# Two dense batches and three sorted groups in place of one and four, at the end of a decoder layer

### What does this kernel compute?

```python
x = layernorm(x + sparse_attention(x))        # 8 heads, top 96 keys per query by an indexer
x = layernorm(x + retention(x, ctx))          # 16 heads with a decay mask
x = layernorm(x + ffn(x))

def ffn(x, gate_w, w1, b1, w2, b2):           # 8 experts, 128 -> 512 -> 128
    probs = softmax(x_flat @ gate_w.T)
    topk_probs, topk_idx = top_k(probs, 2)
    hidden = relu(einsum('th,ehf->tef', x_flat, w1) + b1[None])
    all_out = einsum('tef,efh->teh', hidden, w2) + b2[None]
    gathered = take_along_axis(all_out, topk_idx[:, :, None], axis=1)
    return sum(gathered * topk_probs[:, :, None], axis=1)
```

### What does the change do?

The sorted groups become (0, 1), (2, 3) and (4, 5), with 15 tiles each, 45 in all. Batches 6 and 7 are dense, with 8 units each. In step 8, twelve slots and one more hold the third group's tiles, and slots 11.5 to 19 hold batch 6's units 0 to 7 and the first half of unit 8; batch 7's units follow. From the third group's tile 3 on (`ALONE`), tiles use the wider set of PSUM banks that the last group used before. The transposed tokens `x2T`, the gates `gg` and the sums `accd` get one part for each dense batch. Batch 6's norm and store (`dense_end(0)`) stand behind the second matrix of unit 9, batch 7's at the end.

```diff
-GROUPS = tuple((b, most_tiles(b)) for b in ((0,), (1, 2), (3, 4), (5, 6)))
-DENSE = NB - 1
+GROUPS = tuple((b, most_tiles(b)) for b in ((0, 1), (2, 3), (4, 5)))
+SORTED = sum(len(b) for b, _ in GROUPS)
+DENSE = tuple(range(SORTED, NB))
+UNITS = NE * len(DENSE)
...
-ALONE = 3
+LAST = len(GROUPS) - 1
...
-MEAN_LATE = 8
-END_SLOTS = (0, 1, 2, 3, 7, 8, 9, 9.5, 10, 11, 11.5, 12, 13, 13.5, 14, 15, 15.5, 16, 17, 17.5, 18, 19)
+SUM_LATE, MEAN_LATE, NORM_LATE = 3, 5, 6
+END_SLOTS = (0, 1, 2, 3, 4, 5, 6, 7, 8, 9, 9.5, 10, 11)
+DENSE_SLOTS = (11.5, 12, 13, 14, 15, 16, 17, 18, 19)
...
+ALONE = min(k for (step, _), (g, k) in TILE_AT.items() if g == LAST and step == NB)
...
-        hs = qall[:, 1 - DENSE % 2, :].rearrange("p (u f c) -> p u f c", u=2, f=4)
-        accd, gg = xr[:, 1 - DENSE % 2, :, :], sb("gg", [128, 2, NE])
+        hs = qall[:, 0, :].rearrange("p (u f c) -> p u f c", u=2, f=4)
+        accd, gg = [xr[:, n % 2, :, :] for n in DENSE], sb("gg", [128, len(DENSE), 2, NE])
...
+            def unit(e):
+                if e < NE:
+                    dense_first(e)
+                if e >= 1:
+                    dense_second(e - 1)
+                if e == 1:
+                    for n in late:
+                        collect(n)
+                if e == 4:
+                    for n in late:
+                        summed(n)
+                if e == 6:
+                    means(late[0])
+                if e == 7:
+                    normed(late[0])
+                    means(late[1])
+                if e == 8:
+                    normed(late[1])
...
+                    if step == NB:
+                        for at_ in (s, s + 0.5):
+                            if at_ in DENSE_SLOTS:
+                                unit(DENSE_SLOTS.index(at_))
...
-            late = [n for n in range(DENSE) if GROUP_OF[n] == ALONE]
-            for e in range(NE + 1):
-                if e == NE:
-                    normed(late[1])
-                dense(e)
-                if e == 1:
-                    for n in late:
-                        collect(n)
...
-            dense_end()
+            for v in range(NE, UNITS):
+                dense_first(v)
+                if v > NE:
+                    dense_second(v - 1)
+                if v == NE + 2:
+                    dense_end(0)
+            dense_second(UNITS - 1)
+            dense_end(1)
...
-            def load_expert(e):
-
-                t = TILES + e
-                if e < NW:
+            def load_expert(v):
+
+                t = TILES + v
+                if v < NW:
                     sp.wait_ge(t_out.sem, t_out.at(t - NW, 1))
                 else:
-                    sp.wait_ge(e_out.sem, e_out.at(e - NW, 1))
-                sp.dma_start(wt[:, t % NW, :], io["experts"][e]).then_inc(d_wt[t % NW].sem, 16)
+                    sp.wait_ge(e_out.sem, e_out.at(v - NW, 1))
+                sp.dma_start(wt[:, t % NW, :], io["experts"][v % NE]).then_inc(d_wt[t % NW].sem, 16)
...
+            def dense_first(v):
+
+                t = TILES + v
+                pe.wait_ge(d_wt[t % NW].sem, d_wt[t % NW].at(t // NW, 16))
+                for half in range(2):
+                    if v == 0:
+                        pe.wait_ge(t_h.sem, t_h.at(TILES - 1, 1))
                     else:
+                        pe.wait_ge(e_h.sem, e_h.at(v - 1, half + 1))
+                    w = (bH, bG)[half]
+                    for f in range(2):
+                        lo = 256 * half + 128 * f
+                        last = MM(w[:, 256 * f:256 * f + 256], wt[:, t % NW, lo:lo + 128], x2T[:, DENSE[v // NE] % 2, :],
+                                  start=True, stop=True)
+                    last.then_inc(e_first.sem, 1)
...
+            def dense_second(v):
+
+                t = TILES + v
+                pe.wait_ge(e_h.sem, e_h.at(v, 2))
+                if v < 2:
+                    pe.wait_ge(t_out.sem, t_out.at(TILES - 1, 1))
+                else:
+                    pe.wait_ge(e_out.sem, e_out.at(v - 2, 1))
+                for r in range(2):
+                    for f in range(4):
+                        last = MM(bW[v % 2][:, 128 * r:128 * r + 128], hs[:, v % 2, f, 128 * r:128 * r + 128],
+                                  wt[:, t % NW, W2_AT + 128 * f:W2_AT + 128 * f + 128], start=(f == 0), stop=(f == 3))
+                last.then_inc(e_second.sem, 1)
...
-                if i.n == DENSE:
+                if i.n in DENSE:
                     gates(i, k)
+                    dve.sem_inc(own_vd.sem, own_vd.per - od.k)
+                    od.k = own_vd.per
                     return
```

More of the change, by code:

```diff
@@ L51, in most_tiles @@
     return (2 * len(batches) * L + NE * 127) // 128
-GROUPS = tuple((b, most_tiles(b)) for b in ((0,), (1, 2), (3, 4), (5, 6)))
-DENSE = NB - 1
-GROUP_OF = [next(g for g, (b, _) in enumerate(GROUPS) if n in b) for n in range(DENSE)]
+GROUPS = tuple((b, most_tiles(b)) for b in ((0, 1), (2, 3), (4, 5)))
+SORTED = sum(len(b) for b, _ in GROUPS)
+DENSE = tuple(range(SORTED, NB))
+UNITS = NE * len(DENSE)
+GROUP_OF = [next(g for g, (b, _) in enumerate(GROUPS) if n in b) for n in range(SORTED)]
 FIRST_TILE = [sum(n for _, n in GROUPS[:g]) for g in range(len(GROUPS) + 1)]
 TILES = FIRST_TILE[-1]
-ALONE = 3
+LAST = len(GROUPS) - 1
 NX, NW, NO, NG = 4, 4, 3, 2
@@ L80, in plan @@
     gather, first, second, third = {}, {}, {}, {}
-    for n in range(DENSE):
+    for n in range(SORTED):
         g = GROUP_OF[n]
-        if g < ALONE:
+        if g < LAST:
             step, s = ends[g]
-            s += 2 + 4 * (n - GROUPS[g][0][0])
-            for table, late in ((gather, 0), (first, 3), (second, MEAN_LATE), (third, MEAN_LATE + 1)):
+            s += 2 + 2 * (n - GROUPS[g][0][0])
+            for table, late in ((gather, 0), (first, SUM_LATE), (second, MEAN_LATE), (third, NORM_LATE)):
                 table[step + (s + late) // NS, (s + late) % NS] = n
@@ L327, in build @@
         lrow = sb("lrow", [1, len(GROUPS), MOST], I32)
-        x2T = sb("x2T", [128, L])
+        x2T = sb("x2T", [128, 2, L])
         acc = sb("acc", [128, 2, 2, DM])
@@ L419, in build @@
         e_first, e_h, e_second, e_out = (sig(n, k) for n, k in (("e_first", 2), ("e_h", 2), ("e_second", 1), ("e_out", 1)))
[L420 removed]
+        own_ve, r_gate, e_ln = sig("own_ve", 0), sig("r_gate", 1), sig("e_ln", 2)
         t_flip, t_xt, t_first, t_h, t_second, t_out = (
@@ L425, in tile_no, with alone, first_bank, flip_bank @@
             return FIRST_TILE[g] + k
-        def first_bank(g, t):
-            return bH if g < ALONE else (bH, bG)[t % 2]
-        def program(stage_a, stage_b, stage_c, stage_d, tile_list, fetch, tile, collect, summed, means, normed, dense, dense_end):
-            listed = {GROUPS[g][0][-1] + 2: g for g in range(len(GROUPS))}
+        def alone(g, k):
+            return g == LAST and k >= ALONE
+        def first_bank(g, k):
+            return (bH, bG)[(k - ALONE) % 2] if alone(g, k - 1) else bH
+        def flip_bank(g, k):
+            return (bS, bM)[tile_no(g, k) % 2][:, 0:128] if alone(g, k - 2) else bR[:, 128:256]
+        def second_bank(g, k):
+            return bW[tile_no(g, k) % 2] if alone(g, k) else bR
+        def program(stage_a, stage_b, stage_c, stage_d, tile_list, fetch, tile, collect, summed, means, normed, dense_first, dense_second, dense_end):
+            listed = {GROUPS[g][0][-1] + 2: g for g in range(len(GROUPS))}
+            late = [n for n in range(SORTED) if GROUP_OF[n] == LAST]
+            def unit(e):
[16 more added lines that the diff above has]
+                    normed(late[1])
             for step in range(-2, NB + 1):
@@ L638, in tile @@
                         load_weights(g, k + NW - 1)
-                    elif g == ALONE and k + NW - 1 >= n:
+                    elif g == LAST and k + NW - 1 >= n:
                         load_expert(k + NW - 1 - n)
@@ L657, in normed, with dense_end @@
                 sp.dma_start(out[n].rearrange("(t p) d -> p t d", p=128), acc[:, n % 2, :, :]).then_inc(d_out[n % 2].sem, 16)
[L659 to L667, removed]
+            def dense_first(v):
+                if 0 < v and v + NW - 1 < UNITS:
+                    load_expert(v + NW - 1)
+            def dense_second(v):
+                pass
+            def dense_end(d):
+                n = DENSE[d]
+                sp.wait_ge(e_ln.sem, e_ln.at(d, 2))
+                sp.dma_start(out[n].rearrange("(t p) d -> p t d", p=128), accd[d][:, :, :]).then_inc(d_out[n % 2].sem, 16)
+            program(stage_a, stage_b, stage_c, stage_d, tile_list, fetch, tile, collect, summed, means, normed, dense_first, dense_second, dense_end)
             for s_ in d_out:
@@ L849, in normed, with dense_first, dense_second, dense_end @@
                                             ALU.subtract, ALU.mult).then_inc(f_ln.sem, 1)
-            def dense(e):
+            def dense_first(v):
                 pass
-            def dense_end():
```

(108 more changed lines are left out.)

16 lines of the change are left out of this document (3 added, 13 removed).

### Where does the old version spend its time?

How to read it: one execution, slowest core, us unless ns; L and a number is a source line. 1 busy time by engine, 2 the same in 40 slices (tenths; PEclk the granted TensorE clock), 3 DMA queues, 4 the chain that set the end, 5 groups by cost and what they waited for, 6 DMA issues and landing times.

```text
span 727.6 us, 22380 instructions
## 1 busy us (share of the span) xinstructions
PE 594.2 (82%) x8245; PEld 455.3 (63%) x8245; DVE 479.0 (66%) x1743; ACT 365.8 (50%) x1273; POOL 279.6 (38%) x441
## 2 busy tenths in 40 slices
PE   5478969987898999688989997897959995378794
PEld 4255646664577677446776777556746774178784
DVE  1949759868975897588758975776656764124334
ACT  4345636655465766354657664534525553135332
POOL 0406615604920291369312901698130002540062
PEclk9999987998899999867999999877979999579898
DMA  4210190030427330414273334141553340547751
GB/s 156 68 43 21 25 314 18 21 122 19 129 58 237 92 96 22 135 40 127 65 238 124 98 88 161 37 143 36 170 155 96 100 130 19 189 122 223 229 169 50
DMA packets 57251, 79.74 MB, mean 110 GB/s; under 512 B 9200, under 2 KB 45368, under 8 KB 55992
## 3 DMA queue, kind: packets, MB, share of 16 engines
q1 hardware_dynamic: 55352, 74.65, 33.7%
q0 software_dynamic: 1792, 3.67, 1.7%
HBM read 61.69 MB, written 10.32 MB: 99 GB/s over the span
## 4 chain that ended last, share of the span: by engine, by line
PE 37%; issue 11%; POOL 9%; DVE 8%; ACT 7%; another core or an unknown queue 3%; DMA 1%; POOLq 0%; DVEq 0%; ACTq 0%
PE bH L1240 5%; PE bR L1257 4%; PE bG L1029 4%; PE bM L870 4%; ACT qV L1503 3%; PE bS L1048 2%; PE bM L1076 2%; PE bM L1071 2%; PE bW L1257 2%; PE bR L1162 2%; ACT ht L1535 2%; PE bC L1179 1%; POOL gb L805 1%; PE bS L1045 1%
## 5 line engine op out<-in xcount | busy, mean ns | idle before, releaser
L1449 ACT ACTIVATE pp<-pp,nmx 128x224 f32<-128x224 f32 x96 | 46.5, 485 | 91.3 <-DVE nmx L1765 90.2
L1535 ACT ACTIVATE ht<-bH,wt 128x128 f32<-128x128 f32 x192 | 54.7, 370 | 39.9 <-PE bH L1240 38.6
L1772 DVE TENSOR_TENSOR gs<-bG,rank_t 96x512 f32<-96x512 f32 x96 | 65.4, 681 | 12.8 <-PE bG L1029 12.2
L1835 DVE TENSOR_TENSOR sm<-bC,cst 128x512 f32<-128x512 f32 x64 | 43.5, 680 | 39.3 <-PE bC L1179 28.3
L1257 PE MATMUL bR<-wt,ht 128*128 128x128 f32 x328 | 48.8, 296 | 15.4 <-DVE taken L1912 12.9
L1240 PE MATMUL bH<-xt,wt 128*128 128x128 f32 x384 | 55.9, 292 | 4.5 <-issue 3.5
L1029 PE MATMUL bG<-oh,kspl 128*96 128x512 f32 x160 | 57.9, 444 | 0.3 <-issue 0.3
L1753 DVE TENSOR_SCALAR ppn<-pp,rls 128x224 f32<-128x224 f32 (+1 forms) x128 | 47.9, 374 | 14.8 <-DVE rls L1750 0.9
L1257 PEld LDWEIGHTS bR<-wt,ht 128*128 128x128 f32 x328 | 44.7, 206 | 20.6 <-issue 14.7
L763 POOL TENSOR_TENSOR r<-x,cst 128x256 f32<-128x256 f32 x8 | 5.9, 732 | 129.8 <-DVE x L1799 129.8
L1240 PEld LDWEIGHTS bH<-xt,wt 128*128 128x128 f32 x384 | 51.7, 206 | 6.2 <-issue 4.6
(11 more groups left out here) (297 smaller groups left out, 1574.5 us busy)
## 6 DMA issues: line engine op xcount, KB each, us to landing
wt<-in_experts SPq DMA_DIRECT2D x64, 578.0 KB
sidx<-far_slots SPq DMA_DIRECT2D x8, 1536.0 KB, 7.2
vstk<-gs SPq DMA_DIRECT2D x96, 64.0 KB
xs<-sorted_tokens SPq DMA_DIRECT2D x56, 64.0 KB
expert_rows<-ot SPq DMA_DIRECT2D x56, 64.0 KB, 3.6
sorted_tokens<-acc SPq DMA_DIRECT2D x11, 256.0 KB, 7.4
cst<-shape_constants SPq DMA_DIRECT2D x1, 1603.5 KB, 6.4
xn<-in_x SPq DMA_DIRECT2D x8, 128.0 KB, 6.8
```

Source lines behind the costliest of these rows:

```text
L1449: AC(pp[:, s % 2, 0:w], bS[:, 0:w] if s < T0 else pp[:, s % 2, :], ACT.Exp, scale=1.0 if s < T0 else -1.0, bias=nmx[:, s % 2:s % 2 + 1], a ...
L1535: last = AC(ht[:, t % 2, f, :], w[:, 128 * f:128 * f + 128], ACT.Relu, bias=wt[:, t % NW, FF + f:FF + f + 1])
L1772: TT(gs[:, g % 2, :].rearrange("p (t j) -> p t j", j=FAR), bG[0:96, :].rearrange("p (t j) -> p t j", j=FAR), rank_t[:, :].rearrange("p (o ...
```

### What were the times without the change?

| | before |
|---|---|
| time, median of 3 runs | 721.46 us (718.66 to 722.37) |
| the profiled execution: its time, its span | 729.37 us, 727.6 us |
| mean granted TensorE clock, share of full | 0.907 |
| PE busy | 594.2 us (82%) |
| DVE busy | 479.0 us (66%) |
| ACT busy | 365.8 us (50%) |
| POOL busy | 279.6 us (38%) |
| weight loads for tiles and units | 64 of 578 KB |

### What was expected?

The prediction took TensorE's in-order queue to decide the last stretch, from about 597 us. Its terms, -16 - 4 + 6 + 3 - 5 = -16 us, led from 721.5 to about 705 us, range 693 to 719.

### What happened to the run time?

Faster: a run takes 2.8% less time than it did.

| | before | after |
|---|---|---|
| time, median of 10 runs | 723.59 us (718.66 to 729.12) | 706.08 us (698.57 to 716.98) |
| profiled execution: its time, its span | 729.37, 727.6 us | 711.54, 709.7 us |
| mean granted TensorE clock | 0.907 | 0.917 |
| PE busy | 594.2 us | 600.6 us |
| weight loads of 578 KB | 64 | 61 |

The ratio of the times is 0.9715, with a 95% interval of 0.9661 to 0.9769: 17.5 us faster by the medians. The ratio leaves out the changed kernel's slower executions, of which the profiled one is one (the means of the rest are 724.0 and 703.4 us).

A forecast was written before the change was run, and what follows sets the result against it.

The forecast's parts named there:

- The standstill of 16 us: Last stretch: TensorE's chain stands still 16.17 us until batch 6 is sorted and scattered; removing this wait gains 16 us.
- Some 4 us of matmuls at half clock: Behind the standstill in the last stretch, matmuls run at the low clock; the change gains some 4 us there.
- Net 6 us of added work: TensorE's moved work: eleven tiles fewer, 22 us, against eight units more, 28 us; net plus 6 us.
- Five of the eleven tiles leave the earlier steps: Steps before the last, TensorE the fullest engine: five tiles fall out, but not all shows; plus 3 us.
- Five us from the end: Kernel's end: the last batch's norm no longer waits for GpSimd's rows until 722.4 us; minus 5 us.
- The other side, units of 5 us for want of weights: Last stretch: weight loads and gathers starve units, 5 us each, not 3.5; 24 us lost, about 729 us; slower chance 0.08.

### Why was the prediction right in its number and wrong in its reasons?

It forecast 705 us, 16 us less than before; measured were 706.1 us, 17.5 us less. That the sum came out is luck, since two errors cancelled. By its terms, some 9 us were to come from the last part, behind the last batch's attention output (-16 - 4 - 5 for waits, clock and end, +28 - 12 for work), and some 7 us from the steps ahead of it (-10 + 3). In the traces the last part became 23.0 us shorter, and what lies ahead of it 5.1 us longer.

**The main cause.** The last batch's chain no longer stands still beside an idle TensorE: from its attention output to its retention output it takes 38.5 us in place of 57.5. These 19.0 us are more than the whole gain of 17.5 us, and three variants of the changed kernel show about the same stretch (37.9, 38.5 and 38.5 us). Two things stand behind it.
- GpSimd's indirect transfers are gone from this stretch. In the kernel before, a run of them held ScalarE for 8.2 us after its matmuls had ended. Leaving out the sixteen that scatter and gather there, with the tiles' wait for the rows gone too, which alone brought nothing, brought 7.9 us (ratio 0.9891; the stretch took 49.3 us), and giving only the scatter to SP as plain transfers 6.9 us (0.9903).
- The third group's tiles fill the early part of the chain, and TensorE runs at the full clock there in place of 0.73 of it. This is read from the traces; these tiles have no run of their own, and the some 11 us that are left of the 19 are not divided between the tiles and the clock.

From the retention output to the end the kernel takes 64.5 us in place of 68.5, although it has seven more units there, in place of eight or nine tiles. Batch 6's units stand in the last batch's gaps: with all units put behind the last step the changed kernel took 712.5 us, ratio 0.9877 to the kernel before against 0.9715, some 12 us by the ratios and 7.7 us in the last part by the traces. And the end behind the last matmul is shorter, 5.9 us in place of 9.6.

**The standstill of 16 us "because the fourth group's first tile waits until batch 6 is sorted and scattered": wrong.** With the last group's rows and list ready ahead of time, the kernel before took 724.1 us, ratio 1.0023, and ScalarE's standstill was still 16.1 us. The profile had named it "an unknown queue", and the prediction gave it to the nearest wait that it knew. The piece has two halves: 8 us in which ScalarE waits for the scores that TensorE and VectorE make in turns, and 8.2 us in which all that it needs is there. ScalarE goes on 2.0 us after the last of twelve back-to-back indirect transfers, with the wait and without it. The amount came right since the change does both: it moves those transfers out of the chain, and it puts tiles into the half that remains.

**Some 4 us of matmuls at half clock: right in kind.** The granted clock from attention output to retention output of the last batch rose from 0.73 to 1.00, and eight matmuls of a tile that took 2.07 us behind the idle stretch take 0.89 to 1.17 us now. An estimate from the trace before: six such groups ran wholly or partly at the lower level in this stretch, 11.0 us together, where they take 6.6 us at the upper, so 4.4 us, of which 2.9 behind the standstill; the last batch's own matmuls come on top. What of it reaches the end of the kernel, no run tells.

**Net 6 us of added work, at 2.0 us for a tile and 3.5 us for a unit: right in its prices.** A unit takes 0.87 + 0.86 + 1.78 = 3.5 us and a tile 0.89 + 0.11 + 0.89 = 1.9 us in the changed kernel, and TensorE's busy time over the whole kernel rose by 6.4 us (594.2 to 600.6). But this is not a loss of 6 us of time: in the last part TensorE was busy for 4.7 us more and idle for 27.7 us less.

**Five of the eleven tiles leave the earlier steps, some 10 us, of which 3 will not show: wrong, those steps became longer.** This is the second error. Ahead of the last batch's attention output the changed kernel has five tiles fewer but 40 indirect transfers in place of 32, and it comes 5.1 us later. Four traces that run the kernel before unchanged up to there have it at 595.1 to 601.6 us, two of the changed kernel at 604.8 and 606.7, so that the loss is clear of this spread and its size is not. Steps with no indirect transfer take 70 to 71 us, and those with sixteen 83 to 86 us in these two traces. Before, the step of the last attention had none (71.3 us); after, it has the third group's scatter and the second group's gather (82.6 us). With the scatter's eight left out it took 75.4 us, and with only the tiles' wait for the rows removed 79.3 us. The step of batch 2's attention, which lost four tiles and four indirect transfers, became shorter (70.3 to 63.4 us). The long steps could be read in the profile before: 85.7 us with sixteen, 75.3 with twelve.

**Five us from the end: right in kind, 3.7 us.** The prediction took the end of the last matmul for 715.5 us. That was the last unit but one; the last one's matmuls ended at 718.0 us, and its addition stood behind the norms of the rows that GpSimd gathered. In the changed kernel those rows are done at 679 us, and the last norm has nothing else to wait for.

**The other side, units of 5 us for want of weights: did not come.** Batch 7's eight units take 29.1 us, 3.6 us each, with 61 weight loads in all. Among batch 6's units ScalarE has one stop of 3.5 us, at 656 us, which shows the hold again: it copies `x2T` at 659.55 us, 1.7 us after the last gather (656.91 + 0.95); TensorE pauses for 0.4 us only. The kernel before has the like at 703 us, with 4.3 us for ScalarE and 1.5 us for TensorE. That units hold up the last batch's chain did come: with all units behind it, its logits are there 11 us sooner. But the kernel as a whole is then slower.

### What carries over to other kernels?

A wait that the profile can't name ("remote", "an unknown queue") is not to be given to the nearest dependency: look at when its inputs were ready, on the engine that makes them, and then at what else began and ended with it. Here two rows told it: the matmuls that ScalarE needed had ended at 625.45 us, and GpSimd's last indirect transfer ended at 631.60 us, 2.0 us before ScalarE went on; with the presumed wait removed alone, the time stayed the same (ratio 1.0023). And a change that moves a sort or a scatter by a step moves its price with it: count the indirect transfers in each step, before and after, as one counts matmuls.

### What did the runs show of the hardware?

An indirect transfer takes GpSimd 0.95 us and follows the one ahead after 0.30 us, and while a run of them lasts, ScalarE or VectorE can stand still though their inputs are ready, until 0.8 to 2.1 us after its last one. This was seen at 616 to 633 us and again at 696 to 707 us in the kernel before, and at 648 to 660 us in the changed one. Not every run holds them (four transfers at 639 to 644 us in the kernel before held neither). With eight of the twelve given to SP as plain transfers of the same bytes, ScalarE was held for 2.4 us, behind the four that stayed, in place of 8.2. For the two ways of issuing, the Trainium skill, page "DMA: Bandwidth & Descriptors", section "SWDGE vs HWDGE vs iDMA", says that GpSimd builds descriptors in software and SP's path builds them in hardware; the trace agrees as far as the 0.95 us of GpSimd for each go.

What in ScalarE and VectorE is held stays open. The Trainium skill, page "Runtime: NRT & Kernel Launch", section "Instruction fetch mechanics", says that each engine's sequencer fetches its next instructions through a DMA queue of its own; whether such a fetch is what stands behind GpSimd's transfers, no run here shows. The traces don't settle it: instruction packets travel within these runs, but the last one before ScalarE goes on ended 1.4 us ahead of it in the kernel before and 4.4 us ahead with the wait for the sort removed, and no view tells whose they are.
